# A third column of the table gather fetched row by row from ScalarE's DMA queue

## What was changed

`BY_ROW` goes from 2 to 3, so three of the 128 columns are fetched row by row and GpSimd gathers 125. SyncE fetches columns 1 and 2 of the three, as many rows as before. Column 0 is fetched by ScalarE: in slots 8 to 39 it issues four one-row DMAs a slot, behind the diagonals of that slot, and in every eighth of those slots it first loads 32 addresses into registers. ScalarE waits for the row addresses before its slot 0, and at the end of the turn for its 128 rows.

```diff
-BY_ROW = 2
+BY_ROW = 3
+ACT_FIRST, ACT_ROWS = 8, 4
...
-row_ps row_idx row_in
+row_ps row_idx row_in act_row_in
...
-                for column in range(BY_ROW):
+                for column in range(1, BY_ROW):
                     for part in range(128 // LOAD):
                         fetch_rows(column, part)
...
-                sp.wait_ge(s["row_in"], 16 * 128 * BY_ROW)
+                sp.wait_ge(s["row_in"], 16 * 128 * (BY_ROW - 1))
...
+            def fetch_rows(slot):
+
+                first = (slot - ACT_FIRST) * ACT_ROWS
+                if not 0 <= first < 128:
+                    return
+                if first % LOAD == 0:
+                    _, found[:] = nc.values_load_multi_w_load_instructions(
+                        m.row_idx[0:1, first:first + LOAD], engines=[mybir.EngineType.Activation],
+                        min_val=0, max_val=(HEADS * NK_HEAD - 1) * ROW_BYTES,
+                        skip_runtime_bounds_check_because="two key numbers and a head number")
+                for token in range(first, first + ACT_ROWS):
+                    act.dma_start(m.rows[token:token + 1, 0, :].bitcast(U8),
+                                  dram["table_bytes"][:, bass.ds(found[token % LOAD], ROW_BYTES)])\
+                        .then_inc(s["act_row_in"], 16)
...
+            if do_g:
+                act.wait_ge(s["row_idx"], 1)
             for slot in range(SLOTS):
                 if do_g:
                     diagonals(slot)
+                    fetch_rows(slot)
...
+            if do_g:
+                act.wait_ge(s["act_row_in"], 16 * 128)
```

More of the change, by code:

```diff
@@ L797, in diagonals @@
                 last.then_inc(s["g_diag"], 1)
+            found = []
+            def fetch_rows(slot):
[11 more added lines that the diff above has]
+                        .then_inc(s["act_row_in"], 16)
             def stage_g(slot):
```

## The program it belongs to

```python
kv_scores, indices = _pk(x, Wq_pk, pk_keys)            # 16 of 128*128 rows, per token and head
ind = indices + offsets[None, None, :, None]
k = jnp.einsum('bnhk,bnhkd->bnhd', kv_scores, keys_table[ind])
v = jnp.einsum('bnhk,bnhkd->bnhd', kv_scores, values_table[ind])
```

## Baseline

| | |
|---|---|
| time, median of 3 runs | 10368.28 us |
| the profiled execution: its own time, its span | 10362.03 us, 10360.3 us |
| mean granted TensorE clock | 0.861 |
| TensorE busy | 7907.4 us (76%) |
| VectorE busy | 5675.4 us (55%) |
| ScalarE busy | 5372.4 us (52%) |
| GpSimd busy | 7696.1 us (74%) |
| row fetches on SyncE's queue | 16384, 1.0 KB each |
| indirect gathers on GpSimd's queue | 7400 + 640 + 24 |

### Its profile

The page is one execution under the profiler, slowest core; times in us unless marked ns, Lnnn a source line. Parts: engine busy times, 40 slices in busy tenths (PEclk is TensorE's granted clock), DMA queues, the critical chain, the costliest instruction groups (busy, mean ns, idle before and its releaser), DMA issues. The chain is left out here.

```text
span 10360.3 us, 181070 instructions
## 1 busy us (share of the span) xinstructions
PE 7907.4 (76%) x39808; PEld 6152.5 (59%) x39808; DVE 5675.4 (55%) x35406; ACT 5372.4 (52%) x16589; POOL 7696.1 (74%) x8083
## 2 busy tenths in 40 slices
PE   5777777777777777777777777777777777877777
PEld 3565655656566556665565565566665655655565
DVE  5545555555556455555555564555555645555542
ACT  3455555555555555555555555555555555555553
POOL 5777777777777777777777777777777777777773
PEclk7888888888888888888888888888888888888987
DMA  3333333333333333333333333333333333333331
GB/s 112 108 108 108 108 109 108 108 109 108 108 109 108 109 109 108 108 109 108 109 108 109 108 108 109 108 108 109 108 109 109 108 109 108 108 109 108 108 108 47
DMA packets 458062, 1106.21 MB, mean 107 GB/s; under 512 B 149697, under 2 KB 198849, under 8 KB 456961
## 3 DMA queue, kind: packets, MB, share of 16 engines
q0 software_dynamic: 387072, 1057.48, 35.5%
q1 hardware_dynamic: 70080, 41.12, 1.4%
HBM read 1093.81 MB, written 4.19 MB: 106 GB/s over the span
## 5 line engine op out<-in xcount | busy, mean ns | idle before, releaser
L412 POOL DMA_INDIRECT ring<-table,idx_g x7400 | 7062.3, 954 | 2255.7 <-issue 2238.6
L480 PE MATMUL G<-ring,diag 128*128 128x256 f32 x16128 | 4752.9, 448 | 1274.7 <-DMA ring<-table,idx_g 932.6
L480 PEld LDWEIGHTS G<-ring,diag 128*128 128x128 f32 x16128 | 3447.2, 223 | 2245.4 <-DMA ring<-table,idx_g 1129.5
L795 ACT ACTIVATE diag<-ident,w_g 128x128 f32<-128x128 f32 x8192 | 2585.6, 390 | 1044.2 <-PE G L480 1039.7
L1092 DVE SCALAR_TENSOR_TENSOR junk<-iota,posf,ci 128x54 f32<-128x54 f32 x7680 | 1563.9, 269 | 11.2
L412 POOL DMA_INDIRECT ring<-table,idx_l x640 | 605.6, 946 | 195.0 <-issue 172.8
L1092 DVE DVE_READ_ACCUMULATOR junk<-iota,posf,ci 128x1 f32 x7680 | 604.0, 79 | 0.0
L1009 DVE FIND_INDEX8 topi<-top,sims 128x8 uint32<-128x128 f32 x2048 | 555.1, 281 | 0.0
L811 ACT ACTIVATE catt<-catt,cnm 128x128 f32<-128x128 f32 x1024 | 394.9, 387 | 181.4 <-DVE cnm L1175 179.5
L1006 DVE MAX8 top<-sims 128x8 f32<-128x128 f32 x2048 | 483.9, 276 | 8.7 <-ACT sims L741 6.2
L741 ACT ACTIVATE cq<-C 128x512 f32<-128x512 f32 x256 | 152.8, 597 | 608.8 <-PE C L538 550.3
(11 more groups left out here) (255 smaller groups left out, 11882.0 us busy)
## 6 DMA issues: line engine op xcount, KB each, us to landing
rows<-table SPq DMA_DIRECT2D x16384, 1.0 KB
ring<-table,idx_g POOLq DMA_INDIRECT x7400
ring<-table,idx_l POOLq DMA_INDIRECT x640
params_sb<-params SPq DMA_DIRECT2D x1, 6010.0 KB, 17.5
ax<-x SPq DMA_DIRECT2D x64, 64.0 KB, 2.6
aadj<-adj SPq DMA_DIRECT2D x64, 64.0 KB
cadj<-adj SPq DMA_DIRECT2D x64, 64.0 KB
out<-dres SPq DMA_DIRECT2D x64, 64.0 KB
```

The source lines that it names most:

```text
L412: pool.indirect_dma_start(out=m.ring[:, n % RING, k, :], out_offset=None, in_=dram["table"], in_offset=bass.IndirectOffsetOnAxis(ap=column ...
L480: last = pe.matmul(m.G0[:, 0:ROW], m.diag[:, groups_before(h, r) % DIAGS, k, :], m.rows[:, at, :] if by_row else m.ring[:, n % RING, k, :] ...
L795: last = act.activation(m.diag[:, before % DIAGS, k, :], m.ident[:, :], ACT.Copy, scale=m.w_g[:, at:at + 1])
```

## A guess before measuring

GpSimd's back-to-back gathers were taken to set the pace: 10368 less 64 x 1.26 = 81 us gives 10287 us, and 10 us given back makes about 10297 us. The range was 10275 to 10450 us.

## On the chip

Run time went down by 0.68%.

The changed kernel takes 10296.53 us (median of 4 runs, 10292.16 to 10305.18), where the kernel before takes 10367.33 us in the same comparison: a ratio of 0.9932, 95% interval 0.9915 to 0.995, so 71 us or 0.7% faster, with 10297 forecast. Run once more beside its variants it took 10301.96 us against 10363.05, ratio 0.9941 (0.9927 to 0.9954), which is 61 us faster.

The account below looks back on a forecast made before the run.

Parts of the forecast that it names:

- GpSimd's pace: GpSimd's gathers follow one another at about 1.26 us; one fewer in each of 64 turns saves 81 us.
- The margin at the turn's end: Time between the new index copy's end and GpSimd coming to it: predicted to fall from 2.5 to 1.3 us.
- ScalarE's lag of 15 us: In slots 8 to 39, ScalarE needs 95 us in about 80 us, so it falls some 15 us behind.
- TensorE coming 10 to 13 us late: TensorE, waiting for ScalarE's copies and weights, leaves slot 39 10 to 13 us late and just catches up by turn's end.
- Ten microseconds given back: Perhaps a few tenths of a microsecond a turn lost as TensorE just catches up by the turn's end, 10 us in all.
- The way to the other side: Lag not made good, barrier 3.5 us later, GpSimd waits 2.2 us a turn: 10430 us; slower by over 0.2% had 0.26.

## Afterwards

### Why the forecast time was right, and one of its steps wrong

The main cause is GpSimd's pace. GpSimd gathers without a pause but its issue, and one gather fewer in each of 64 turns is worth 1.26 us each. The kernel with that gather taken away and nothing put in its place took 10282.62 us, 80.4 us under the kernel before; the prediction had 81 us. In the same comparison the whole change took off 61 us: these 80 us less 19 that ScalarE's fetches give back. In the first comparison it took off 71 us. That its median, 10296.53 us, lies within 1 us of the forecast 10297 is in part luck: run again, the same kernel took 10301.96 us, and the 10 us that the prediction took off for the fetches came from something else than it said.

**The margin at the turn's end: right.** The prediction read 2.5 us from one turn and expected 1.3 us to be left. Over 62 turns the medians are 2.76 and 1.45 us, and GpSimd never waited there in the changed kernel: its longest pause between gathers was 0.32 us, apart from the start. The slack is smaller than the margin says, though. Where GpSimd does wait for the copy, its gather starts 0.27 us after it, and three turns of the changed kernel already stand there.

**ScalarE's lag of 15 us: wrong, by two and a half times or more.** The prediction added 49 us of issue to 46 us of activations in a stretch of 80 us, as if they ran one after the other. The price was about right: 128 issues 0.30 us apart and four loads of addresses at 2.15 us make 47 us, by an estimate from the trace. The sum was not. The trace shows 0.21 us issues beside activations that keep starting 0.29 to 0.30 us apart, and 6320 of the 8192 issues overlap an activation. What shows as a hold-up are the address loads, with pauses of 3.4 us at two of the four; how the lag divides between loads and issues wasn't tried apart. Counted from the turn's index copy, as medians over 59 turns before and after (the ends of ScalarE's instructions, worked out from the two traces):

| ScalarE's instruction | before, us | after, us | later by |
|---|---|---|---|
| last copy of `sims` | 36.56 | 40.30 | 3.7 |
| last scaling of `catt` in the first attention | 46.51 | 51.72 | 5.2 |
| `cnT` | 87.45 | 92.06 | 4.6 |
| `dz` | 93.51 | 95.02 | 1.5 |
| `dobd` | 123.76 | 125.29 | 1.5 |
| last `cgT` | 140.02 | 139.74 | -0.3 |

So the lag is at most about 5 us, or 6 if one takes for comparison the kernel that also gathers one column less but fetches nothing in its place (40.30 against 35.72, 51.72 against 45.67, 92.06 against 85.99). It is down to 1.5 us (2.8 by the other comparison) by the end of the fetches (their last one is issued 106 us into the turn) and gone at the turn's end. The steps built on the 15 us fall with it: nothing depends on TensorE coming 10 to 13 us late and just catching up.

**Ten microseconds given back: too low by 4 to 9 us, and for another reason.** The prediction put them down to a lag that isn't quite made good at the turn's end. Measured, the fetches cost 14 us when added alone to the kernel before (ratio 1.0014, 1.0005 to 1.0023) and 19 us as the difference between the changed kernel and the one without fetches. GpSimd doesn't wait for them; its gathers get longer, by 11 us of busy time in both pairs (7073.5 against 7062.3 us, 7076.6 against 7065.5). With ScalarE delayed by copies, and no DMA of its own at all, the kernel before became slower by about as much (10377.04 against 10361.49 us) and its gathers as long (7073.7 us). So timing alone does it: work of the turn moves by a few microseconds, and GpSimd's gathers meet VectorE's operations with two tensor inputs at other points. Of the 113 gathers over 1.1 us in the changed kernel 112 overlap one; before there were 77.

The extra length lies in those overlaps and nowhere else. What the gathers under a TENSOR_TENSOR with both inputs in SBUF took above 0.946 us each, summed, is 58.2 us in the changed kernel against 46.8 without the fetches, and 53.8 with the fetches alone and 56.0 with the copies against 42.9 before. Gathers that meet no TENSOR_TENSOR take 0.949 us in the mean in all of these kernels, which speaks against the fetches' own transfers. The overlaps are not more, but fewer (1028 against 1068, 1044 and 1010 against 1110); each costs more. What decides the cost of a single one stays open.

The Trainium skill, GPSIMD Engine Reference, section "Key points", says that GpSimd shares its SBUF interfaces with VectorE and contends with VectorE instructions in a two-port mode or with two SBUF inputs. The traces agree: in the changed kernel the gathers that overlap a TENSOR_TENSOR take 0.986 us in the mean, and the others 0.949. They also show that it is the two inputs in SBUF that count, and not a long operation. In the kernel before, 39 gathers met no operation of VectorE but the 0.69 us TENSOR_TENSOR that reads one input from PSUM, and 35 met only a TENSOR_REDUCE of 1.22 us: none of them took more than 0.949 us.

What stays open: the 11 us of longer gathers are not the whole of the 14 to 19 us. Up to the start of the last gather they are: the profiled executions reach it at 10144.98 us in the changed kernel and 10133.59 without the fetches, and at 10221.89 with the fetches alone and 10221.53 with the copies against 10209.97 before. Whatever else the fetches cost should lie behind it, in the last turns, which gather nothing. These took 149.4 to 158.4 us in six profiled executions, and the lower TensorE's granted clock was in the first 40 us of them, the longer they took: 149.4 us at 0.91 (fetches alone), 150.3 at 0.87 (before), 151.8 at 0.83 (the changed kernel again), 153.1 at 0.82 (gather taken away), 156.9 at 0.69 (copies), 158.4 at 0.67 (the changed kernel). The kernels don't fall into groups by it, and single executions of one kernel differ by up to 18 us. Whether the change moves this part wasn't tried.

**The way to the other side: it exists, but the change stays clear of it.** The prediction said that if the lag isn't made good, the barrier comes late and GpSimd waits about 2.2 us a turn for its indices: 10430 us. With the same fetches in slots 32 to 63, and no slots behind them in which to catch up, GpSimd waited for them in 61 turns, 3.5 us in the mean, and the time was 10470.63 us. The prediction's sum gives 64 x (3.5 - 1.26) = 143 us and 10511 us for such a wait: too much, since the 3.5 us hold the 0.30 us that stand before every gather, and the gathers were shorter here (7619.0 us in sum, 7644.6 in the changed kernel). With twice the DMAs in slots 8 to 39 it waited 628.6 us in all, 10901.67 us.

### What to carry to other kernels

Where one engine runs without a pause, the price of taking one of its operations away can be read off the profile to within a microsecond or so; what needs care is the engine that takes the work over. DMA issues on ScalarE's queue were cheap here while activations were queued in front of them, and the loads of their addresses were not; put both early enough in a loop body that the engine is level again before the barrier, and look at the smallest margin that the critical engine has there: here it fell from 2.76 to 1.45 us, and another carried gather of 1.25 us taken away would leave less than the 0.27 us at which GpSimd waits. A change that only moves work in time can also cost something by itself, when GpSimd issues its gathers beside operations of VectorE with both inputs in SBUF.

### What the runs showed of the hardware

- DMA issues of ScalarE's queue (0.21 us each, about 0.30 us apart in a row, 16 in 5.07 us) run beside activations that are already queued; 128 of them a turn, with four loads of addresses, left ScalarE 5 to 6 us behind at most, 256 left it 16 us behind at the turn's end, where GpSimd waited 10 us.
- A load of 32 addresses from SBUF into ScalarE's registers (TENSOR_LOAD) took 2.13 to 2.29 us in the changed kernel, and once the queued activations were done, none followed until it and the issues behind it were through: pauses of 3.4 us.
- One indirect gather of GpSimd takes 0.946 us in the median and up to 1.46 us; nearly all of the long ones overlap a TENSOR_TENSOR of VectorE with both inputs in SBUF. The operation under which many of the longest fall isn't the one that gives way: the TENSOR_TENSOR of `dL` took 0.680 us in the median in the kernel before, and 0.685 at most.
- A delay of a few microseconds on ScalarE, with no other change, cost 15.6 us in 10361.49 (ratio 1.0015, 1.0006 to 1.0025); 11.4 us of it are gathers of the turn's own groups that became longer, in those overlaps.
